# Loading the MoE weights of a fused transformer stack in eight pieces, later

### Which function is being tuned?

```python
def _moe(x, gW, gb, W1, b1, W2, b2):
    B, T, d = x.shape
    xf = x.reshape(-1, d)
    gates = jax.nn.softmax(xf @ gW + gb, axis=-1)
    top2_scores, top2_idx = jax.lax.top_k(gates, 2)
    w = (jax.nn.one_hot(top2_idx, NUM_EXPERTS, dtype=xf.dtype) * top2_scores[..., None]).sum(1)
    h = jax.nn.relu(jnp.einsum('nd,edf->enf', xf, W1) + b1[:, None, :])
    y = jnp.einsum('enf,efd->end', h, W2) + b2[:, None, :]
    out = jnp.einsum('ne,end->nd', w, y)
    return out.reshape(B, T, d)
```

### Which lines change?

The two weight loads no longer start when SyncE has issued the loads before them. SyncE first waits until TensorE has done the second half of a_av of group 0, a_av.1:0 in the notation stage.part:group of the order list. It then loads two experts at a time, 256 KB: four pieces of W1 and four of W2, each issued once the one before it has landed. The matmuls that first read the weights wait for all four pieces.

```diff
--- before.py
+++ after.py
@@ -47,6 +47,8 @@
 WQ1T, WK1, WV1, FWQ, FWK, FWV, FWO = range(7)
 
 
+PARTS = 4
+
 def rep(ap, axis, n):
     ap = ap.unsqueeze(axis)
     shape = list(ap.shape)
@@ -206,8 +208,15 @@
                 sp.dma_start(rows[:, 2 * P:R_END], wide(rows_in[2 * P:R_END])).then_inc(ld_rows, 16)
                 sp.dma_start(gw_s[:], gw).then_inc(ld_gate, 16)
                 sp.dma_start(b2_s[0:E], b2).then_inc(ld_b2, 16)
-                sp.dma_start(w1_s[:], w1).then_inc(ld_w1, 16)
-                sp.dma_start(w2_s[:], w2).then_inc(ld_w2, 16)
+                after(sp, "TensorE", "a_av", 0, 1)
+                for part, (dst, source, landed) in enumerate(((w1_s, w1, ld_w1), (w2_s, w2, ld_w2))):
+                    if part:
+                        sp.wait_ge(ld_w1, 16 * PARTS)
+                    for n in range(PARTS):
+                        if n:
+                            sp.wait_ge(landed, 16 * n)
+                        experts = slice(n * E // PARTS, (n + 1) * E // PARTS)
+                        sp.dma_start(dst[:, experts], source[:, experts]).then_inc(landed, 16)
                 for stage, k, g in steps_of("SyncE"):
 
                     after(sp, "VectorE", "e_fin", g, k)
@@ -1270,7 +1279,7 @@
                     e, c = divmod(k, FCH)
                     if e == 0:
                         after(pe, "ScalarE", "e_xT", g)
-                        pe.wait_ge(ld_w1, 16)
+                        pe.wait_ge(ld_w1, 16 * PARTS)
                     elif e >= 2:
 
                         after(pe, "ScalarE", "e_h", g, FCH * (e - 2) + FCH - 1)
@@ -1279,7 +1288,7 @@
                 def e_y(g, e):
                     after(pe, "ScalarE", "e_h", g, FCH * e + FCH - 1)
                     if e == 0:
-                        pe.wait_ge(ld_w2, 16)
+                        pe.wait_ge(ld_w2, 16 * PARTS)
 
                         after(pe, "ScalarE", "g_t", g)
                     elif e == 2:
```

### Where does the old version spend its time?

How to read it: one execution, slowest core, us unless ns; L and a number is a source line. 1 busy time by engine, 2 the same in 40 slices (tenths; PEclk the granted TensorE clock), 3 DMA queues, 4 the chain that set the end, 5 groups by cost and what they waited for, 6 DMA issues and landing times.

```text
span 121.6 us, 2966 instructions; the slowest of 8 cores (117.9 to 121.6 us)
## 1 busy us (share of the span) xinstructions
PE 104.6 (86%) x1109; PEld 81.6 (67%) x1109; DVE 83.2 (68%) x266; ACT 60.5 (50%) x153; POOL 33.4 (27%) x54
## 2 busy tenths in 40 slices
PE   6589981799899977899988788999999999999930
PEld 4357861586676755468666555658998899998830
DVE  0223964565659998899999978389986654439672
ACT  1328193166748666433716871734894345722500
POOL 4010396192079034135300505530000200001212
PEclk9976999558999999999999999999999999999998
DMA  2899995000000000000000000000000000000001
GB/s 61 201 246 274 284 267 210 3 5 0 5 0 5 5 0 0 0 0 0 0 5 0 3 5 3 0 0 5 0 0 5 0 0 0 0 0 8 24 22 43
DMA packets 3551, 5.14 MB, mean 42 GB/s; under 512 B 1096, under 2 KB 2896, under 8 KB 3280
## 3 DMA queue, kind: packets, MB, share of 16 engines
q1 hardware_dynamic: 2832, 4.42, 12.8%
q10 hardware_dynamic: 704, 0.52, 2.2%
HBM read 4.68 MB, written 0.26 MB: 41 GB/s over the span
## 4 chain that ended last, share of the span: by engine, by line
PE 66%; issue 15%; ACT 5%; POOL 4%; DVE 4%; DMA 3%; ACTq 1%; POOLq 0%; DVEq 0%
PE ps L914 59%; DMA xin<-in_x 3%; PE ps L921 2%; POOL rstd L252 2%; ACT A L345 2%; PE ps L1203 1%; POOL hT L318 1%; DVE st L582 1%; PE ps L932 1%; ACT hqT L479 1%; ACTq L191 1%; POOL xhb L288 1%; PE ps L1107 1%; PE ps L1089 1%; DVE src L597 1%
## 5 line engine op out<-in xcount | busy, mean ns | idle before, releaser
L345 ACT ACTIVATE PT<-ps,const 128x256 f32<-128x256 f32 x32 | 13.2, 467 | 11.4 <-PE ps L914 11.4
L914 PE MATMUL ps<-xmT,w_s 128*128 128x256 f32 x64 | 16.9, 387 | 0.0
L914 PEld LDWEIGHTS ps<-w_s,PT 128*128 128x128 f32 x128 | 15.9, 192 | 1.0 <-ACT PT L345 0.3
L914 PE MATMUL ps<-w_s,PT 128*128 128x128 f32 x128 | 16.4, 276 | 0.1
L914 PE MATMUL ps<-zeros 128*128 128x256 bf16 x94 | 14.5, 306 | 1.1 <-POOL zeros L219 1.1
L252 POOL TENSOR_TENSOR rstd<-mv,mhalf 128x2 f32<-128x2 f32 x10 | 7.4, 741 | 25.6 <-DVE mv L589 25.2
L914 PEld LDWEIGHTS ps<-zeros 128*128 128x128 bf16 x94 | 10.0, 110 | 3.7 <-POOL zeros L219 1.1
L914 PEld LDWEIGHTS ps<-xmT,w_s 128*128 128x128 f32 x64 | 11.0, 190 | 1.5 <-issue 0.4
L864 DVE SCALAR_TENSOR_TENSOR acc<-ps,wgt,acc 128x128 f32<-128x128 f32 x28 | 8.8, 343 | 3.2 <-PE ps L914 2.9
L345 ACT ACTIVATE xT<-ps 128x256 f32<-128x256 f32 x6 | 2.3, 384 | 12.2 <-PE ps L921 11.4
L259 POOL TENSOR_TENSOR rstd<-mv,mhalf 128x1 f32<-128x1 f32 x4 | 2.2, 558 | 21.4 <-DVE mv L884 21.4
(11 more groups left out here) (213 smaller groups left out, 239.4 us busy)
## 6 DMA issues: line engine op xcount, KB each, us to landing
w_s<-in_w SPq DMA_DIRECT2D x2, 1024.0 KB, 11.1
wraw<-in_ffn SPq DMA_DIRECT2D x1, 560.0 KB, 8.8
wdir<-in_wdir SPq DMA_DIRECT2D x1, 448.0 KB, 9.4
rows<-in_rows SPq DMA_DIRECT2D x1, 324.0 KB, 8.6
cT<-in_ctxT ACTq DMA_DIRECT2D x2, 128.0 KB, 4.8
out_dram<-res SPq DMA_DIRECT2D x4, 64.0 KB, 1.6
xin<-in_x SPq DMA_DIRECT2D x1, 128.0 KB, 4.0
w0T<-in_w ACTq DMA_DIRECT2D x1, 128.0 KB, 5.2
```

What stands on the lines that cost most here:

```text
L345: act.activation(dst, source, f, **kw).then_inc(done["ScalarE"][g], 1)
L914: return pe.matmul(o, l, r, start=start, stop=stop)
```

### How long did it take before?

| | |
|---|---|
| time, median of 3 runs | 123.18 us (122.96 to 123.62) |
| the profiled execution's own time | 123.45 us |
| its span, slowest core (core 1); all cores | 121.6 us; 117.9 to 121.6 us |
| busy: TensorE, VectorE, ScalarE, GpSimd | 86%, 68%, 50%, 27% of the span |
| DMA moved | 5.14 MB, of it 0.20 MB instructions (queues q8 and q14) |
| the two weight loads, 1024 KB each | 11.1 us from issue to landing (median) |
| first matmul that reads w1_s, w2_s | 78.8 us, 83.6 us |
| TensorE's idle time within the matmuls of a_av on cores 1, 5, 6 | 2.82, 3.10, 2.00 us |

### What was predicted before the run?

The prediction took TensorE's stream of instructions to set the end in this stretch. From 123.2 us it took 2.8 for the stop and 1.5 for the clock, giving 118.9 us, range 117.2 to 120.8.

### What happened to the run time?

Change in run time: -3.6%.

The changed kernel takes 118.82 us (median of 4 runs, 118.15 to 119.48), the kernel before, run beside it, 123.38 us (4 runs, 122.96 to 123.62). The ratio is 0.964, with a 95% interval of 0.9553 to 0.9727: faster. Ratios leave out a run that is over 1.5% longer than the fastest of its kernel. The profile after is of the run of 119.48 us, the longest of the four.

The account below looks back on a forecast made before the run.

Parts of the forecast that it names:

- The cause: instructions that came late: First weighted values, after 49 of 64 matmuls: TensorE's next instructions not yet fetched, the small fetch queued behind 2 MB of weights.
- The stop, 2.8 us: TensorE's 2.82 us wait in the first weighted values on the slowest core: its removal gives 2.8 us.
- The clock, 1.5 us: Granted clock of 0.5, then 0.8, after the stop: at most 2.9 us are the clock's, half counted, 1.5 us.
- The late weights cost nothing: Weights first needed at 78.8 us: eight pieces begun near 19 us would have over 7 us each, so no cost.
- The feared second stop: Later fetches queue behind the pieces, one stop becomes two, clock falling after each: near 124.5 us; slower by over 0.5%: 0.04.

### Why the prediction came out

The measured time, 118.82 us, is next to the predicted 118.9 us. The main cause is as forecast: TensorE's stop of 2.82 us and the low clock behind it went when the loads of the expert weights were out of the way. One of the terms was mis-sized, and that the number came so close is in part luck.

- **The cause: instructions that came late.** The prediction read TensorE's stop of 2.82 us in the middle of the weighted values as instructions not yet fetched, held up behind the 2 MB of expert weights. The trace shows an instruction packet that fits: before, it moves at 17.6 to 19.1 us, some 2.5 us ahead of the end of the stop, after at 12.9 to 14.2 us, and the stop is gone on all eight cores. With eight more matmuls on zeros ahead of the weighted values the stop came exactly eight matmuls earlier in them, so it follows the count of instructions and no data. With only one of the two weight loads early, the packet came at 15.8 to 16.8 us, the stop shrank to 0 to 2.27 us, and the kernel took 119.86 us in its one run. No row names the engine that the packet is for; that it is TensorE's rests on these shifts. The Trainium skill, page "Runtime: NRT & Kernel Launch", section "Instruction fetch mechanics", says that each engine's instructions are streamed in blocks of 16 KiB through a DMA queue while the block before is executed. The trace agrees: packets of 0.02 MB, 9 of them for 0.15 MB on one queue. The section calls the cost of a crossing "mostly hidden"; here it was 2.82 us on the slowest core, and hidden only once the two whole loads were out of the queue.
- **The stop, 2.8 us.** Right: 2.82 us of the slowest core's span went with it.
- **The clock, 1.5 us.** Mis-sized. On the slowest core TensorE stood still for 2.82 us, and behind that its clock was granted at 0.50 from 22 to 25 us, the lower of its two levels (1.2 GHz), and at 0.66 on average from 25 to 30 us. What the stretch lost beyond the stop is 2.44 us there (0.02 to 2.44 over the cores). The prediction took half of the 2.9 us by which the slowest core's span was longer than the fastest's, beyond its longer stop; of these 2.9 us the clock has 2.42 (2.44 - 0.02), and the other 0.46 are the slowest core's later start of the weighted values (17.78 against 17.32 us). After the change the clock is 1.00 in that stretch on all cores.
- **What hid that error: luck.** The slowest core gained 14.94 - 9.71 = 5.23 us between the start of the weighted values and the first transpose of the FP4 values. But the slowest core after is another one, which begins the weighted values at 19.02 us, where the slowest before began at 17.78: its clock is granted at 0.66 on average from 10 to 18 us. That takes 1.24 us back, so the profiled spans differ by 121.6 - 117.6 = 4.0 us, near the predicted 4.3. The prediction had no term for this. It comes and goes: the other seven cores of that execution begin at 15.8 to 17.2 us, and of the four runs after the two in which one core's mean clock was 0.96 took 119.48 and 119.27 us, the other two 118.15 and 118.38 us. The kernel before had such a dip too, where the stop covered it in part: one core, with its clock at 0.50 from 12.5 to 19.2 us, began the weighted values last, at 18.67 us, and then stopped for 1.24 us only, as the packet set the end of the stop.
- **The late weights cost nothing.** Right: they are on chip near 45 us and first read at 74.8 us.
- **The feared second stop** from pieces that meet a later fetch did not come. Nor did it when both loads went whole, late and back to back (118.14 us), but there no instruction packet of this queue moved while the loads did. With only the second load late, the packet behind it was held back, to 4.6 to 6.2 us after the end of the stop against 2.4 to 3.0 us in the kernel before, and TensorE did not stop again.
- **Of the edit itself**, the prediction did not say which half would do it. Either does: the late start without pieces gives 118.14 us, the pieces without the late start 118.64 us, and the intervals of their ratios overlap.

### What carries over to other kernels?

An engine that stops between two equal instructions, at the same one on every core and with no releaser in the profile, may be out of instructions: look in the DMA list for the instruction packet that moves just before the stop ends. Large loads that are not needed for a long time should not be in the DMA queue when such a packet is due; delay them behind a stage, or load them piece by piece. Count more than the stop: here the lower clock after it cost 2.44 us on top of a stop of 2.82 us, and it must be read core by core, since the slowest core sets the time.

### What did the runs show of the hardware that was not expected?

- The stop ends 2.3 to 2.9 us after the instruction packet is first seen, on all cores of the kernel before, although on the slowest the packet itself takes about 1 us of one DMA engine (5.9% of 16 engines over 1 us). With one weight load early, the core whose packet came at 15.9 us, 2.5 us before its 49th matmul was done near 18.4, did not stop at all. After the change the packet is seen 2.4 to 5.2 us before the weighted values even begin.
- The packet waits some 4.2 us behind 2 MB of weights (5.7 against 1.5 us) and some 2.6 us behind 1 MB, so it is not served at once. Behind 2 MB it is not the last either: 0.37 to 0.72 MB of the loads move after it. Behind 1 MB it nearly is: 0.00 to 0.34 MB move after it, on four cores at most 0.05. The Trainium skill, page "DMA: Bandwidth & Descriptors", section "Queues, rings and completion order", says that a DMA engine takes turns between queues packet by packet. A weight packet takes about 0.27 us of a DMA engine (40 packets, 66.3% of 16 engines over 1 us), so a wait of 4.2 us is more than turns of one packet would suggest; the profile does not show the moment of the request, and the mechanism stays open.
- A stop lowers the clock on some cores and not on others: behind 2.00 us (core 6 before) and 2.27 us (core 0 with one load late) the stretch lost 0.02 us to it, behind 1.73 us on core 4 of the same run 29.02 - 16.41 - 9.68 - 1.73 = 1.20 us. So its length alone does not decide it.
